# One attention kernel: the masks of a pair's maxima behind all its products, and two low parts of VectorE ahead of the ring

## The chip, the cores and the metric

The kernel runs on one core of a Trainium2 chip. The metric is the device time of one execution in microseconds. Before the change it is 1065.99 us, the median of three runs (1065.67 to 1068.83). Lower is better.

## The reference

A transformer layer on 2048 tokens of width 128. The condition vector gives six modulation rows. The input is normalised and modulated, and goes through attention with 16 heads of 64: queries and keys are rotated (rope), the scores get a linear bias by distance (ALiBi) and a causal mask, then softmax, weighted values and an output projection. A second normalisation and a mixture of eight experts with a sigmoid gate follow. What matters here, cut from the reference:

```
q = q * cos + _rotate_half(q) * sin
k = k * cos + _rotate_half(k) * sin
scores = jnp.einsum('bhqd,bhkd->bhqk', q, k) / jnp.sqrt(jnp.float32(f))
scores = scores + alibi[None]
scores = jnp.where(causal == 0, -1000000000.0, scores)
weights = jax.nn.softmax(scores, axis=-1)
attn = jnp.einsum('bhqk,bhkd->bhqd', weights, v)
```

## The kernel before

All operands that need more than half precision are split into a high and a low part, and products are summed over the parts. After a prologue (normalisation, values of all heads, the first heads' queries and keys) the program goes through 16 slots, one for each head, and ends with the output projection and the experts.

In a slot each engine runs its own loop `for p in range(NPAIR)` over 18 pairs of score strips. A strip is 128 keys by up to 512 queries, held with the keys on the partitions. In pair p of head h TensorE does, in this order:

1. what the ring holds for this pair. The ring is three PSUM banks (`ring(k)`, `NR = 3`), taken in turn by 39 entries a head: 34 banks of row maxima of the next head (`max_bank`), one turn of the maxima (`turn_maxima`) and four blocks of the projection of queries and keys three heads ahead (`project`). An entry waits in `ring_free` until the entry three before it was taken by VectorE. Pair 0 has banks 0 to 2, pair 2 banks 6 and 7, pair 3 banks 8 to 10, pair 6 banks 16 to 18, pair 7 banks 19 and 20, pair 8 banks 21 to 23, pair 9 banks 24 to 26, pair 10 banks 27 and 28, pair 11 banks 29 to 31 and then projection 0, pair 12 banks 32 and 33, pair 13 the turn, pairs 14, 15 and 17 projections 1, 2 and 3;
2. the scores of pair p + 3 (`score`), whose PSUM banks must have been exponentiated;
3. the weighing of the two strips of pair p with the values (`weigh`), narrow matmuls that wait for the strip's low part.

A bank of maxima on the diagonal needs the causal mask. It is added by a matmul of a bf16 unit matrix with a bf16 mask (line 1174), behind the fp32r products of that bank (line 1169). Masked are banks 0, 1, 6, 7, 8, 17, 18, 31, 32 and 33. Pairs 0, 1, 3, 4, 9, 10, 16 and 17 have masked scores (line 1202).

VectorE in pair p does the normalisation of a finished block of queries (lines 633 and 640), then what the ring holds (the reduction of a bank to maxima, line 613; the negation of the turned maxima, line 624; the rotation of a projected block, lines 589 and 592), the maximum over all banks in pair 12 (line 618), its share of the low parts of pair p + 1 (line 480, `weights_low`), and a low block of queries and keys (line 603) in four of the pairs. GpSimd takes the other low parts and the sum of a rotated block (line 1013), in pairs 13, 14, 15 and 17. Of the pairs 0, 3, 8, 14, 16 and 17 VectorE has the low part of the odd strip (1, 7, 17, 29, 33, 35); all others are GpSimd's, but in the last head, where VectorE has every odd one. ScalarE exponentiates the pair p + 2 twice, once to fp16 (line 877) and once to fp32 (line 878). SyncE issues the DMAs that place the parts of queries and keys; none of its calls is touched.

The order on each engine is written out by hand in these loops; waits are on semaphores that count.

Of the kernel before, what the change touches and what calls it, by code (L numbers as in the profile page):

```python
# [16 lines left out]
D = 128  # L17
# [56 lines left out]
        MAXES.append([(_q + 1 - TPB, TB * (_a - 1), 2 * P, 0, True), (_q + 1, TB * _a, 2 * P, 2 * P, True)])  # L74
NM = len(MAXES)

NR = 3
# [38 lines left out]


PARTED = [2 * p in BLOCK_END for p in range(NPAIR)]  # L120

# [105 lines left out]
def low_by(h, j):  # L227

    return LOW_BY[h.pair * 2 + h.par == H - 1][j]
# [7 lines left out]
def wait(engine, semaphore, value):  # L237

    if value > 0:
        engine.wait_ge(semaphore, value)  # L240


def build(nc, x, c_col, wmod, cossin, ext, consts, wqk, bqk, wv, bv, wout, bout,
          wg, bg, w1, b1, w2, b2, out):
    ctx = ExitStack()
    with ctx:
# [6 lines left out]
        def sem(name):  # L253
            return ctx.enter_context(nc.semaphore(name))
# [146 lines left out]
        s_qk = sem("rope_sum")  # L401
        s_hi = sem("qk_high_part")
        s_lo = sem("qk_low_part")
        s_mm = sem("max_bank_scored")
        s_red = sem("max_bank_reduced")
        s_m = sem("row_maxima")
        s_mt = sem("row_maxima_turned")
# [56 lines left out]
        def index(h):  # L464

            return h.pair * 2 + h.par
# [16 lines left out]
        def ring(k):  # L483
            return psB[:, 1 + (k % NR), :]
# [18 lines left out]
        def _(dve):  # L503
# [101 lines left out]

            def reduce_bank(g, k):
                m = RING[k][1]
                wait(dve, s_mm, g.count(NM, m + 1))
                if m == 0:

                    wait(dve, s_m, g.count(1, 0))
                for qt, k0, w, col, _ in MAXES[m]:
                    red = dve.tensor_reduce(mxp[:, qt, k0 // TB:k0 // TB + 1], ring(k)[:, col:col + w], AX.X, ALU.max)  # L613
                red.then_inc(s_red, 1)
# [47 lines left out]
            def output_weights(step):  # L662
# [12 lines left out]
                elif step > 2:  # L675
# [3 lines left out]
                                      ring(1)[:, 0:D].unsqueeze(1).to_broadcast([P, HALF, D]),  # L679
                                      ALU.add).then_inc(s_x2, 1)  # L680

            def slot(h, attend, maximum, placing, projecting):
                for p in range(NPAIR):
                    if attend:
                        for b in range(NB - 1):
                            if BLOCK_END[b] // 2 + (not PARTED[BLOCK_END[b] // 2]) == p:
                                normalise(h, b)
                    for k in RING_AT[p] if index(h) or p >= AHEAD else ():
                        kind, n = RING[k]
                        if kind == "max" and maximum:  # L690
                            reduce_bank(h.plus(1), k)
                        elif kind == "turn" and maximum:
                            negate(h.plus(1), k)
                        elif kind == "proj" and projecting:
# [3 lines left out]
                    for j in (2 * (p + LOW_LEAD), 2 * (p + LOW_LEAD) + 1):  # L698
                        if attend and j < NS and low_by(h, j) == 0:
                            weights_low(dve, h, j)  # L700
                        elif maximum and j >= NS and low_by(h.plus(1), j - NS) == 0:
                            weights_low(dve, h.plus(1), j - NS)
# [422 lines left out]
        def _(pe):  # L1125
# [32 lines left out]
                else:  # L1158
                    wait(pe, s_rope, of.plus(3).count(ROPES, 3 * i + 3))

            def max_bank(g, k):
# [5 lines left out]
                first = True  # L1167
                for qt, k0, w, col, diagonal in MAXES[m]:
                    mm = pe.matmul(ring(k)[:, col:col + w], Qx[0:KA, g.par, qt * P:(qt + 1) * P],  # L1169
                                   Kx[0:KA, g.par, k0:k0 + w], start=first, stop=True, skip_group_check=True)  # L1170
                    first = False
# [10 lines left out]
            def score(h, p):  # L1182
                if p == 0:
                    wait(pe, s_kq[h.par], h.turns(KQ))
                    wait(pe, s_mrow[h.par], h.turns(16))
                wait(pe, s_exp, h.count(NPAIR, p - 1))
                for j in (2 * p, 2 * p + 1):
                    bank = psA[:, 2 * (p % 2) + j % 2, :]
                    first = True
                    for kt, q0, w, col in STRIPS[j][1]:  # L1190
                        k = slice(kt * P, (kt + 1) * P)
                        o = bank[:, col:col + w]
                        pe.matmul(o, Kx[0:KM, h.par, k], Qx[0:KM, h.par, q0:q0 + w], start=first, stop=False,  # L1193
                                  skip_group_check=True)
                        first = False
                        mm = pe.matmul(o, Kl[:, h.par, k], Ql[:, h.par, q0:q0 + w], start=False, stop=True,  # L1196
                                       skip_group_check=True)
                for j in (2 * p, 2 * p + 1):
# [5 lines left out]
                mm.then_inc(s_sc, 1)  # L1204

            def weigh(h, j):
                b, segments = STRIPS[j]
# [20 lines left out]
                                       skip_group_check=True)  # L1228
                mm.then_inc(s_pv, 1)

            def slot(h, attend, maximum, placing, projecting):
                for p in range(NPAIR):
                    if attend and PARTED[p]:
                        weigh(h, 2 * p)
                    for k in RING_AT[p] if index(h) or p >= AHEAD else ():
                        kind, n = RING[k]
                        if kind == "max" and maximum:
                            ring_free(h, k, projecting, placing and index(h) > 0)
                            max_bank(h.plus(1), k)
                        elif kind == "turn" and maximum:  # L1240
                            ring_free(h, k, projecting, placing and index(h) > 0)
                            turn_maxima(h.plus(1), k)
                        elif kind == "proj" and projecting:
                            ring_free(h, k, projecting, placing and index(h) > 0)
                            project(h.plus(3), n, ring(k))
                    if not maximum and p == OUTPUT_AT[0]:

                        pe.wait_ge(s_neg, ALL["neg"])
                        pe.wait_ge(s_ld_wo, 16)
                        pe.wait_ge(s_ld, 16 * len(late_loads))  # L1250
                        for c in range(8):
                            mm = pe.matmul(ring(0)[0:1, 0:D], bvc[:, c:c + 1], wo_f[:, c * D:(c + 1) * D],
                                           start=(c == 0), stop=(c == 7))
                        mm.then_inc(s_bvo, 1)
                    if not maximum and p == OUTPUT_AT[2]:
                        pe.wait_ge(s_brow, 2)
                        pe.matmul(ring(1)[:, 0:D], ones[0:1, :], brow[:, 1, :], start=True, stop=True).then_inc(s_bias, 1)
                    if attend:
                        if p + SCORE_LEAD < NPAIR:
                            score(h, p + SCORE_LEAD)  # L1260
                        elif maximum:
                            score(h.plus(1), p + SCORE_LEAD - NPAIR)
                        if not PARTED[p]:
                            weigh(h, 2 * p)
                        weigh(h, 2 * p + 1)
                if maximum and not attend:
                    for p in range(SCORE_LEAD):
                        score(h.plus(1), p)


            def bound_values():
                pe.wait_ge(s_v0, mark["bound"])
# [428 lines left out]
```

## Time and profile before

| | |
|---|---|
| median of three runs | 1065.99 us |
| profiled execution | 1066.27 us |
| its span | 1064.5 us |
| TensorE matmul busy | 1007.2 us, 95% |
| VectorE busy | 915.8 us, 86% |
| ScalarE busy | 791.6 us, 74% |
| GpSimd busy | 741.6 us, 70% |
| chain that ended last | PE 47%, POOL 27%, issue 15%, DVE 7% |

Shares are of the span, over all stages. The slots run from 107 to 821 us of it. Matmuls are pipelined, and the duration shown of one is longer than its place in the stream: for TensorE read the distances between starts. "x3" is a row of three instructions merged, with the time from the first start to the last end; what stands in square brackets is the idle time of that engine before the row and what ended it.

### The profile page before, as it was taken

How to read it: one execution, taken by the hardware profiler on the slowest of the kernel's cores; microseconds unless marked ns; L12 is line 12 of the kernel's file. 1: busy time of each engine (PE TensorE's matmuls, PEld its weight loads, DVE VectorE, ACT ScalarE, POOL GpSimd, SP SyncE). 2: the span in 40 equal slices, each digit the busy share in tenths (PEclk: the TensorE clock that was granted, in tenths of full speed). 3: DMA queues.
4: the chain of work that ended last, by engine and by line, in shares of the span. 5: the costliest groups of instructions: out<-in, count | busy, mean ns of one | idle time of the engine just before them, and what ended most of it. 6: DMA issues, size and time to landing. Idle time of an engine off the chain costs nothing.

```text
span 1064.5 us, 26710 instructions
## 1 busy us (share of the span) xinstructions
PE 1007.2 (95%) x10372; PEld 793.5 (75%) x10372; DVE 915.8 (86%) x1547; ACT 791.6 (74%) x992; POOL 741.6 (70%) x620
## 2 busy tenths in 40 slices
PE   4688999999999999999999999999999988999997
PEld 2455777887778787777887778787887856878776
DVE  7877799999999999999999999997757667888887
ACT  4474877778787877877778787877788677888885
POOL 3366889989899998989989899997778682000000
PEclk9896999999999999999999999998999999999999
DMA  8387343716435362553715445362730554023100
GB/s 219 116 276 163 78 118 59 155 41 126 93 74 144 49 139 67 100 121 55 154 40 127 103 64 137 57 136 61 202 122 20 219 88 73 13 77 59 31 11 10
DMA packets 141072, 106.37 MB, mean 100 GB/s; under 512 B 112361, under 2 KB 116978, under 8 KB 140178
## 3 DMA queue, kind: packets, MB, share of 16 engines
q1 hardware_dynamic: 140946, 104.67, 42.5%
q8 instruction: 82, 1.34, 0.5%
q14 instruction: 44, 0.36, 0.1%
HBM read 36.28 MB, written 17.89 MB: 51 GB/s over the span
## 4 chain that ended last, share of the span: by engine, by line
PE 47%; POOL 27%; issue 15%; DVE 7%; ACT 2%; DMA 1%; POOLq 0%; SPq 0%; DVEq 0%; ACTq 0%
POOL prob_lo L480 22%; PE psB L1169 8%; PE psA L1193 5%; PE psA L1196 5%; POOL qk L1013 3%; PE psB L1223 3%; PE psB L1225 3%; PE psA L1403 3%; PE psB L1227 3%; PE psB L1419 3%; PE psB L1421 2%; PE psA L1405 2%; PE psA L1404 2%; PE psB L1420 2%; DVE mxp L613 2%
## 5 line engine op out<-in xcount | busy, mean ns | idle before, releaser
L480 POOL TENSOR_TENSOR prob_lo<-prob,prob_hi 128x512 f16<-128x512 f32 x468 | 552.5, 1205 | 67.4 <-ACT prob L878 63.6
L877 ACT ACTIVATE prob_hi<-psA 128x1024 f16<-128x1024 f32 (+1 forms) x288 | 281.9, 979 | 156.7 <-PE psA L1196 84.2
L613 DVE TENSOR_REDUCE mxp<-psB 128x1 f32<-128x512 f32 (+3 forms) x640 | 347.7, 600 | 22.6 <-PE psB L1174 11.2
L878 ACT ACTIVATE prob<-psA 128x1024 f32<-128x1024 f32 (+1 forms) x288 | 280.7, 975 | 0.0
L1193 PE MATMUL psA<-Qx,Kx 69*128 69x512 f32 (+3 forms) x640 | 241.6, 382 | 3.0 <-ACT prob L878 2.2
L1223 PEld LDWEIGHTS psB<-v,prob_hi 128*128 128x128 f16 x2176 | 201.1, 96 | 57.6 <-issue 27.5
L1223 PE MATMUL psB<-v,prob_hi 128*128 128x65 f16 x2176 | 235.9, 194 | 8.2 <-POOL prob_lo L480 6.5
L1225 PE MATMUL psB<-v,prob_hi 128*128 128x64 f16 x2176 | 234.8, 196 | 0.0
L1227 PE MATMUL psB<-v,prob_lo 128*128 128x65 f16 x2176 | 233.1, 192 | 0.0
L1196 PE MATMUL psA<-Ql,Kl 128*128 128x512 f32 (+3 forms) x640 | 230.6, 371 | 0.0
L1169 PE MATMUL psB<-Kx,Qx 68*128 68x512 f32 (+3 forms) x640 | 207.5, 414 | 4.9 <-DVE mxp L613 3.4
L1227 PEld LDWEIGHTS psB<-v,prob_lo 128*128 128x128 f16 x2176 | 203.9, 99 | 0.0
L1225 PEld LDWEIGHTS psB<-v,prob_hi 128*128 128x128 f16 x2176 | 203.3, 97 | 0.0
L1193 PEld LDWEIGHTS psA<-Qx,Kx 69*128 69x128 f32 x640 | 123.0, 192 | 19.1 <-ACT prob L878 2.3
L1196 PEld LDWEIGHTS psA<-Ql,Kl 128*128 128x128 f32 x640 | 123.6, 193 | 18.2
L1169 PEld LDWEIGHTS psB<-Kx,Qx 68*128 68x128 f32 x640 | 105.2, 193 | 32.5 <-DVE mxp L613 30.9
L480 DVE TENSOR_TENSOR prob_lo<-prob,prob_hi 128x512 f16<-128x512 f32 (+1 forms) x108 | 104.5, 981 | 21.2 <-ACT prob L878 18.8
L1013 POOL TENSOR_TENSOR qk<-qk,rope_sin 128x512 f32<-128x512 f32 x56 | 92.3, 1649 | 29.6 <-DVE rope_sin L592 28.0
L970 ACT ACTIVATE qk_parts<-psA,b_sb 128x512 fp32r<-128x512 f32 x128 | 88.2, 690 | 27.5 <-PE psB L1421 27.5
L797 DVE TENSOR_TENSOR qk_parts<-prob,qk_parts 128x512 fp32r<-128x512 f32 x128 | 86.1, 702 | 13.2 <-ACT qk_parts L970 12.1
L592 DVE SCALAR_TENSOR_TENSOR rope_sin<-psB,bqk_sb,cs 64x512 f32<-64x512 f32 x112 | 84.0, 750 | 3.6
L603 DVE TENSOR_TENSOR qk_parts<-qk,qk_parts 128x512 fp32r<-128x512 f32 x60 | 73.0, 1217 | 0.0
(186 smaller groups left out, 1440.8 us busy)
## 6 DMA issues: line engine op xcount, KB each, us to landing
Kl<-qk_parts SPq DMA_DIRECT2D x128, 128.0 KB, 3.0
Ql<-qk_parts SPq DMA_DIRECT2D x64, 192.0 KB, 3.3
Kx<-qk_parts SPq DMA_DIRECT2D x64, 128.0 KB
v<-v_scratch SPq DMA_DIRECT2D x32, 256.0 KB, 5.6
att_scratch<-att SPq DMA_DIRECT2D x14, 512.0 KB, 4.1
Qx<-qk_parts SPq DMA_DIRECT2D x32, 192.0 KB
v_scratch<-prob_hi SPq DMA_DIRECT2D x16, 256.0 KB, 2.5
v_scratch<-prob_lo SPq DMA_DIRECT2D x16, 256.0 KB, 2.7
```

What stands on the lines that cost most here:

```text
L480: engine.tensor_tensor(strip(prob_lo, h, j), prob[:, j % (2 * NP), c0:c1], strip(prob_hi, h, j), ALU.subtract).then_inc(s_pl[low_by(h, j)], 1)
L613: red = dve.tensor_reduce(mxp[:, qt, k0 // TB:k0 // TB + 1], ring(k)[:, col:col + w], AX.X, ALU.max)
L877: act.activation(prob_hi[:, 2 * n:2 * n + 2, :].rearrange("p a b -> p (a b)")[:, c0:c1], scores, ACT.Exp)
L878: act.activation(prob[:, 2 * (p % NP):2 * (p % NP) + 2, :].rearrange("p a b -> p (a b)")[:, c0:c1], scores, ACT.Exp).then_inc(s_exp, 1)
L970: act.activation(hidden(qk_hi, q), unit_bank(q), ACT.Relu, bias=b1_sb[:, q % NQ:q % NQ + 1]).then_inc(s_hh, 1)
L1013: pool.tensor_tensor(qk[:, t], qk[:, t], rope_sin[:, b % 2, :], ALU.add).then_inc(s_qk, 1)
L1169: mm = pe.matmul(ring(k)[:, col:col + w], Qx[0:KA, g.par, qt * P:(qt + 1) * P], Kx[0:KA, g.par, k0:k0 + w], start=first, stop=True, skip_g ...
L1193: pe.matmul(o, Kx[0:KM, h.par, k], Qx[0:KM, h.par, q0:q0 + w], start=first, stop=False, skip_group_check=True)
L1196: mm = pe.matmul(o, Kl[:, h.par, k], Ql[:, h.par, q0:q0 + w], start=False, stop=True, skip_group_check=True)
L1223: pe.matmul(o, hi, v[:, 0:VW], start=(kt == 0 and t == 0), stop=False, skip_group_check=True)
L1225: pe.matmul(o[:, 0:DH], hi, v[:, VW:VW + DH], start=False, stop=False, skip_group_check=True)
L1227: mm = pe.matmul(o, lo, v[:, 0:VW], start=False, stop=(kt == TPB * b + min(t, 2)), skip_group_check=True)
```

## The change

TensorE issues in each pair first the products of every bank of maxima (and the turn or projection that the ring holds for the pair), then the masks of these banks, then the scores. The semaphore of a scored bank becomes two: one that counts the banks without a mask, raised by their products, and one for the masked banks, raised by their masks. The prologue still does a bank's masks right behind its products. Within a pair's scores the order stays as it was.

VectorE takes its low parts of the pair p + 1 in pairs 7 and 15 before the ring's work and no longer behind it: strip 17 ahead of the reductions of banks 19 and 20, and strip 33 ahead of the rotation of projection 2.

```
+LOWS_FIRST = (7, 15)
...
-        s_mm = sem("max_bank_scored")
+        s_mm = [sem("max_bank_scored"), sem("max_bank_masked")]
...
             def reduce_bank(g, k):
                 m = RING[k][1]
-                wait(dve, s_mm, g.count(NM, m + 1))
+                masked = MAX_MASKED[m]
+                wait(dve, s_mm[masked], g.count(MAX_MASKED.count(masked), MAX_MASKED[:m + 1].count(masked)))
...
             def slot(h, attend, maximum, placing, projecting):
                 for p in range(NPAIR):
...
+                    if p in LOWS_FIRST:
+                        lows(h, p + LOW_LEAD, attend, maximum)
                     for k in RING_AT[p] if index(h) or p >= AHEAD else ():
...
+                    if p not in LOWS_FIRST:
+                        lows(h, p + LOW_LEAD, attend, maximum)
...
+            def max_masks(k):
+                m = RING[k][1]
                 for qt, k0, w, col, diagonal in MAXES[m]:
                     if diagonal:
                         mm = pe.matmul(ring(k)[:, col + w - P:col + w], eye16[:], maskq[:], start=False, stop=True,
                                        skip_group_check=True)
-                mm.then_inc(s_mm, 1)
+                if MAX_MASKED[m]:
+                    mm.then_inc(s_mm[1], 1)
...
+            def ring_products(h, p, maximum, placing, projecting):
+                for k in RING_AT[p] if index(h) or p >= AHEAD else ():
+                    kind, n = RING[k]
+                    if kind == "max" and maximum:
+                        ring_free(h, k, projecting, placing and index(h) > 0)
+                        max_products(h.plus(1), k)
...
+                    elif kind == "proj" and projecting:
+                        ring_free(h, k, projecting, placing and index(h) > 0)
+                        project(h.plus(3), n, ring(k))
...
+                    ring_products(h, p, maximum, placing, projecting)
...
+                    if maximum and (index(h) or p >= AHEAD):
+                        for k in RING_AT[p]:
+                            if RING[k][0] == "max":
+                                max_masks(k)
+                    if scoring:
+                        score_products(scored, ahead % NPAIR)
+                        score_masks(ahead % NPAIR)
```

## Rows read from the trace of the kernel before

**Rows 1.** Windows, sixth head: its length, then busy us of each engine.
```profile
334.96:380.61 45.65, 45.17 (x579) 36.00 (x576) 43.02 (x73) 35.24 (x42) 41.77 (x36) 1.00 0.47 93
```
**Rows 2.** Timeline, pair 0, TensorE and its weight loads: start us, us, what.
```profile
334.96 0.48 PE L1169 MATMUL psB<-Kx,Qx 68*128 68x512 f32 x1
...
336.05 0.40 PE L1193 MATMUL psA<-Qx,Kx 69*128 69x512 f32 x1
...
335.27 0.10 PEld L1174 LDWEIGHTS psB<-maskq,eye 128*128 128x128 bf16 x1 [0.15 <-issue]
```
**Rows 3.** Timeline, TensorE, the start of pair 8 (banks 21 to 23).
```profile
355.26 0.94 PE L1169 MATMUL psB<-Kx,Qx 68*128 68x512 f32 x3
356.04 0.40 PE L1193 MATMUL psA<-Qx,Kx 69*128 69x512 f32 x1
```
**Rows 4.** Timeline, bank 8's masks in pair 3, VectorE's first reductions of pairs 3, 4.
```profile
343.37 0.29 PE L1174 MATMUL psB<-maskq,eye 128*128 128x128 bf16 x2
...
343.69 1.95 DVE L613 TENSOR_REDUCE mxp<-psB 128x1 f32<-128x256 f32 x4 [0.55 <-PE psB L1174]
346.21 0.69 DVE L613 TENSOR_REDUCE mxp<-psB 128x1 f32<-128x512 f32 x1 [0.57 <-PE psB L1169]
```
**Rows 5.** Timeline, VectorE and GpSimd, pairs 6 to 9.
```profile
353.12 1.32 DVE L603 TENSOR_TENSOR qk_parts<-qk,qk_parts 128x512 fp32r<-128x512 f32 x1
354.37 1.27 DVE L613 TENSOR_REDUCE mxp<-psB 128x1 f32<-128x512 f32 x2
355.56 0.85 DVE L480 TENSOR_TENSOR prob_lo<-prob,prob_hi 128x512 f16<-128x512 f32 x1
...
359.66 1.87 DVE L613 TENSOR_REDUCE mxp<-psB 128x1 f32<-128x512 f32 x3
...
352.74 1.16 POOL L480 TENSOR_TENSOR prob_lo<-prob,prob_hi 128x512 f16<-128x512 f32 x1
```
**Rows 6.** Timeline, TensorE, pair 10 (banks 27 and 28).
```profile
360.48 1.01 PE L1169 MATMUL psB<-Kx,Qx 68*128 68x512 f32 x2
361.33 0.40 PE L1193 MATMUL psA<-Qx,Kx 69*128 69x512 f32 x1
```
**Rows 7.** Timeline, TensorE and VectorE, pair 11 to the turn of the maxima.
```profile
362.66 1.18 PE L1169 MATMUL psB<-Kx,Qx 68*128 68x512 f32 x3
363.68 0.23 PE L1174 MATMUL psB<-maskq,eye 128*128 128x128 bf16 x1
363.93 0.50 PE L1145 MATMUL psB<-hTh,wh 128*128 128x512 f32 x1
...
364.73 0.39 PE L1193 MATMUL psA<-Qx,Kx 69*128 69x512 f32 x1
...
369.14 0.27 PE L1180 MATMUL psB<-eye,mx 128*16 128x128 f32 x1
...
362.00 3.07 DVE L613 TENSOR_REDUCE mxp<-psB 128x1 f32<-128x512 f32 x5
...
368.78 0.22 DVE L618 TENSOR_REDUCE mx<-mxp 128x16 f32<-128x64 f32 x1
```
**Rows 8.** Timeline, pairs 14 of this head to 0 of the next: VectorE, GpSimd, weight loads.
```profile
374.51 0.75 DVE L589 SCALAR_TENSOR_TENSOR qk<-psB,bqk_sb,cs 128x512 f32<-128x512 f32 x1 [0.21 <-PE psB L1147]
...
376.85 2.12 DVE L480 TENSOR_TENSOR prob_lo<-prob,prob_hi 128x512 f16<-128x512 f32 x2
...
374.38 1.28 POOL L1013 TENSOR_TENSOR qk<-qk,rope_sin 128x512 f32<-128x512 f32 x1 [0.94 <-DVE rope_sin L592]
...
376.90 1.79 POOL L1013 TENSOR_TENSOR qk<-qk,rope_sin 128x512 f32<-128x512 f32 x1
...
380.05 0.10 PEld L1223 LDWEIGHTS psB<-v,prob_hi 128*128 128x128 f16 x1 [0.63 <-POOL prob_lo L480]
383.82 0.10 PEld L1223 LDWEIGHTS psB<-v,prob_hi 128*128 128x128 f16 x1 [0.33 <-POOL prob_lo L480]
```

More of the change, by code:

```diff
@@ L75 @@
 NM = len(MAXES)
+MAX_MASKED = [any(g[4] for g in segments) for segments in MAXES]
+MASKED = [any(g[0] >= TPB * STRIPS[j][0] for j in (2 * p, 2 * p + 1) for g in STRIPS[j][1]) for p in range(NPAIR)]
 NR = 3
@@ L680, in output_weights, with lows @@
                                       ALU.add).then_inc(s_x2, 1)
+            def lows(h, p, attend, maximum):
+                for j in (2 * p, 2 * p + 1):
+                    if attend and j < NS and low_by(h, j) == 0:
+                        weights_low(dve, h, j)
+                    elif maximum and j >= NS and low_by(h.plus(1), j - NS) == 0:
+                        weights_low(dve, h.plus(1), j - NS)
             def slot(h, attend, maximum, placing, projecting):
@@ L697, in slot @@
                         maxima(h.plus(1))
[L698 to L702, printed above, removed]
+                    if p not in LOWS_FIRST:
+                        lows(h, p + LOW_LEAD, attend, maximum)
                     for g, b in blocks_at(LOW_AT, p, h, projecting, attend and placing):
@@ L1159, in ring_free, with max_products @@
                     wait(pe, s_rope, of.plus(3).count(ROPES, 3 * i + 3))
-            def max_bank(g, k):
+            def max_products(g, k):
                 m = RING[k][1]
@@ L1166, in max_bank @@
                     wait(pe, s_kx[g.par], g.turns(KX))
-                first = True
-                for qt, k0, w, col, diagonal in MAXES[m]:
+                for n, (qt, k0, w, col, diagonal) in enumerate(MAXES[m]):
                     mm = pe.matmul(ring(k)[:, col:col + w], Qx[0:KA, g.par, qt * P:(qt + 1) * P],
-                                   Kx[0:KA, g.par, k0:k0 + w], start=first, stop=True, skip_group_check=True)
-                    first = False
+                                   Kx[0:KA, g.par, k0:k0 + w], start=(n == 0), stop=True, skip_group_check=True)
+                if not MAX_MASKED[m]:
+                    mm.then_inc(s_mm[0], 1)
+            def max_masks(k):
+                m = RING[k][1]
                 for qt, k0, w, col, diagonal in MAXES[m]:
@@ L1175, in max_bank @@
                                        skip_group_check=True)
-                mm.then_inc(s_mm, 1)
+                if MAX_MASKED[m]:
+                    mm.then_inc(s_mm[1], 1)
+            def max_bank(g, k):
+                max_products(g, k)
+                max_masks(k)
             def turn_maxima(g, k):
@@ L1180, in turn_maxima, with score_products @@
                 pe.transpose(ring(k)[0:NT, 0:P], mx[:], eye[:]).then_inc(s_mt, 1)
-            def score(h, p):
+            def score_products(h, p, signal=True):
                 if p == 0:
@@ L1197, in score, with score_masks @@
                                        skip_group_check=True)
+                if signal and not MASKED[p]:
+                    mm.then_inc(s_sc, 1)
+            def score_masks(p, signals=1):
                 for j in (2 * p, 2 * p + 1):
@@ L1203, in score @@
                                            skip_group_check=True)
-                mm.then_inc(s_sc, 1)
+                if MASKED[p]:
+                    mm.then_inc(s_sc, signals)
+            def score(h, p):
+                score_products(h, p)
+                score_masks(p)
             def weigh(h, j):
@@ L1229, in weigh, with output_products @@
                 mm.then_inc(s_pv, 1)
+            def ring_products(h, p, maximum, placing, projecting):
[4 more added lines that the diff above has]
+                        max_products(h.plus(1), k)
+                    elif kind == "turn" and maximum:
+                        ring_free(h, k, projecting, placing and index(h) > 0)
+                        turn_maxima(h.plus(1), k)
+                    elif kind == "proj" and projecting:
+                        ring_free(h, k, projecting, placing and index(h) > 0)
+                        project(h.plus(3), n, ring(k))
+            def output_products(p):
+                if p == OUTPUT_AT[0]:
+                    pe.wait_ge(s_neg, ALL["neg"])
+                    pe.wait_ge(s_ld_wo, 16)
+                    pe.wait_ge(s_ld, 16 * len(late_loads))
+                    for c in range(8):
+                        mm = pe.matmul(ring(0)[0:1, 0:D], bvc[:, c:c + 1], wo_f[:, c * D:(c + 1) * D],
+                                       start=(c == 0), stop=(c == 7))
+                    mm.then_inc(s_bvo, 1)
+                if p == OUTPUT_AT[2]:
+                    pe.wait_ge(s_brow, 2)
+                    pe.matmul(ring(1)[:, 0:D], ones[0:1, :], brow[:, 1, :], start=True, stop=True).then_inc(s_bias, 1)
             def slot(h, attend, maximum, placing, projecting):
@@ L1234, in slot @@
                         weigh(h, 2 * p)
[L1235 to L1265, printed above, removed]
@@ L1266, in slot @@
-                if maximum and not attend:
-                    for p in range(SCORE_LEAD):
-                        score(h.plus(1), p)
+                    ahead = p + SCORE_LEAD
+                    scored = h if ahead < NPAIR else h.plus(1)
+                    scoring = ahead < NPAIR or maximum
+                    ring_products(h, p, maximum, placing, projecting)
+                    if not maximum:
+                        output_products(p)
+                    if maximum and (index(h) or p >= AHEAD):
+                        for k in RING_AT[p]:
+                            if RING[k][0] == "max":
+                                max_masks(k)
@@ L1271, in bound_values @@
+                    if scoring:
+                        score_products(scored, ahead % NPAIR)
+                        score_masks(ahead % NPAIR)
+                    if not PARTED[p]:
+                        weigh(h, 2 * p)
+                    weigh(h, 2 * p + 1)
             def bound_values():
```

## The prediction

> **What bounds the kernel now.** Read first the busy time of one stretch, the sixth of 16 heads [rows 1]. It is 45.65 us long, and heads 0 to 12 repeat it within 0.6 us; 13 of them are over half of the span. TensorE is busy 45.17 us of it, VectorE 43.02, GpSimd 41.77, ScalarE 35.24, at full clock. So TensorE looks like the bound, but a busy TensorE isn't one at its peak, and VectorE and GpSimd have 6 to 8% to spare. The second view is therefore the timeline by engine of that head: where do equal matmuls stand further apart than elsewhere? Three 512-wide products in three free banks take 355.26 to 356.04, 0.78 us: about 0.31 for the first behind narrow matmuls, then 0.235 each [rows 3]. In pair 10 two take 360.48 to 361.33, 0.85 us where 0.55 would do [rows 6]. In pair 11 three and a mask take 362.66 to 363.93, 1.27 us [rows 7]. VectorE works there without a gap: five reductions from 362.00 to 365.07, starts 0.60 apart, and the maximum over them ends at 369.00; the turn of the maxima on TensorE starts 0.14 behind it, at 369.14 [rows 7]. So from the middle of a head to pair 13 VectorE sets the time, through the ring of three banks. From pair 15 on it is the chain projection, rotation on VectorE, sum on GpSimd, low part: two weighings wait for a low part, with 0.63 and 0.33 us of idle weight queue before them, at 380.05 and 383.82 [rows 8]. Between 384 and about the fourth pair TensorE alone is the bound. That is the map: an edit counts by the stretch it falls in.
>
> **The change part by part.** Times below are of this sixth head; "late" is against the time before, at the same place.
>
> *Fewer switches from products to masks.* Pairs 0, 2, 6 and 12 hold two masked banks; one run of masks remains of two. A run costs more than its columns, since the weight load of a mask comes only with the mask: it starts at 335.27, behind 0.15 us in which nothing shown held it [rows 2]. Pair 0 takes 334.96 to 336.05, 1.09 us; its 1536 columns without masks take about 0.80 (0.78 for 1536 in three matmuls, and one more) [rows 2, 3]. So three masks in two runs cost 0.29; at 0.06 for each (two masks together show 0.29, one 0.23 [rows 4, 7]) that leaves 0.05 for each run. Bounds: 0, and 0.15, the idle shown. I take 0.05. In pair 0 it is swallowed by the wait of 0.33 at the end of that pair, in pair 6 TensorE is ahead of VectorE, and in pair 12 the turn waits for VectorE anyway; it counts in pair 2 alone: 0.05 a head. The Trainium skill (TensorE: Matmul & The Clock Gate, "Architectural detail: the array is 16× 32×32, not 1× 128×128") says that the queue of TensorE pulls weight loads ahead of matmuls in flight. By that rule a switch costs nothing and this gain would be 0; the trace does not agree for a mask behind a product, whose load came with it.
>
> *Pairs 2 and 3.* In pair 3 bank 8 is masked and comes first. Its masks now stand behind two more products, 0.47 us later. Before, VectorE was idle 0.55 us until 343.69, 0.32 after the masks began at 343.37, and again 0.57 us until 346.21, for bank 11 [rows 4]. The first mask-wait becomes longer by about 0.5, the reductions of banks 8 to 10 shift by it, and the second gap of 0.57 takes that up almost whole. Bank 13's product waits for bank 10's reduction, and comes some 0.1 us later than it would. Net of the 0.05 above: 0.06 late. Bounds: -0.05 and +0.15.
>
> *Low part of pair 8 ahead of banks 19 and 20.* Before: low block ends 354.44, reductions 19 and 20 start at 354.37 and about 354.97 and end by 355.64, the low part 355.56 to 356.41 [rows 5]. Its input is there long before: GpSimd took the other strip of that pair from 352.74, and ended it at 353.90 [rows 5]. GpSimd then waits for the next exponential. So the low part can start at 354.37, and takes some 0.7 rather than 0.85; the reductions end 0.60 later, the second at 356.25. TensorE's third product of pair 8 needs bank 20's reduction. Before, that ended at 355.64 and the product stood near 355.81; a product gated by a reduction shows its successor 0.40 behind the end of that reduction (pair 10: reduction 25 ends 360.93, successor 361.33 [rows 6], the reductions three from 359.66 at 0.60 [rows 5]). So the score of pair 11 starts at 356.65 instead of 356.04: 0.61 late. Part comes back: the waits in pairs 9 and 10 vanish, 0.08 (bank 26) and 0.30 (0.85 against 0.55 [rows 6]), 0.38 in all. Pair 11 starts 0.23 late. VectorE had no slack there, so that its reduction of bank 29 is late by the same, within 0.05. I take 0.24. Bounds: -0.16 (VectorE's saving alone, if TensorE's wait came back whole) and +0.61.
>
> *The mask of bank 31 behind projection 0.* This is the largest term. The ring of pair 11 is bank 29, 30, 31, then projection 0, and the new order issues all of these before any mask. The projection takes bank 29's place, so that it waits for that reduction. Before: the mask at 363.68, the reduction of bank 31 the fifth of five, start 362.00 + 2.39 = 364.39, when its mask was long there. After, in the same clock: reduction 29 (third, 363.20 to 363.88), the projection's first matmul at 363.93, its third ends its slot at 364.73, where the score stands now [rows 7]; there the mask goes, and the reduction starts some 0.27 later (0.32 behind the first of two masks, 0.06 apart [rows 4]): 365.00. That is 0.61 late. Everything of VectorE up to the maximum at 368.78 follows without a gap, and the turn at 369.14 waits for it [rows 7]: all 0.61 comes through. The mask itself lengthens TensorE by 0.1 where it waits anyway. Bounds: 0.45 and 0.75; it is fixed by three matmuls of an order written down, which is why I trust it. What would cover it is slack of VectorE between bank 31 and the turn, and rows 7 show none.
>
> *Low part of pair 16 ahead of projection 2's rotation.* Before, VectorE was idle 0.21 until 374.51, rotated until 376.82, and took the low parts from 376.85 [rows 8]. Now the first of them starts at 374.33, as GpSimd's sum of projection 1 becomes ready. The two exclude each other: where a low part went just ahead (376.85), the sum of 376.90 took 1.79, alone it took 1.28 (374.38) [rows 8]. So sum 1 and GpSimd's strip 32 come 0.5 later: that strip was done at about 376.8 (sum 2 follows at 376.90), now at 377.3. Its weighing starts 0.05 behind it and lasts some 0.37 (12 narrow matmuls, an estimate), so that strip 33's starts at 377.70. Before, that waited for VectorE's strip 33, the first of the two from 376.85, done near 377.55, and started near 377.60. Pair 17 starts 0.10 late, and with it projection 3, its rotation, its sum, and strip 2, for which 383.82 waits. Strip 34 (380.05) is level, since the second sum now loses less. I take +0.10; bounds -0.15 (the old wait gone and nothing else) and +0.5 (the whole exclusion). The Trainium skill (SBUF — State Buffer, "Who interferes with whom") calls this an exclusive lock on a shared port: whoever issues first keeps it for the whole instruction. The trace agrees, 1.79 against 1.28.
>
> **Sum.** 0.06 + 0.24 + 0.61 + 0.10 = 1.01 us a head; times 13 heads with a projection, 13.1. Heads 13 and 14 have none; the low part of pair 8 costs perhaps 0.4 in the two together (bounds 0 and 0.8). The last head has no maxima: 0. Together 13.5 us. The profiled execution took 1066.27 (span 1064.5), the median shown is 1065.99; on it 1079.5.
>
> **Rivals.** (a) *Only the mask of bank 31 costs*: VectorE's earlier low parts give back by better places beside GpSimd what the ring loses. For it: the low block of 353.12 took 1.32, against some 0.7 free [rows 5], so each meeting is worth 0.6. 13 x 0.5 = 6.5: 1072.5. (b) *More collisions*: the last low block, now behind the late maximum, meets GpSimd's sum, and delays negation and rotation 1 as well: 0.4 more a head, 1084.7. Against: the low block must come within the 1.3 us of that sum, and I can't place the two so closely. (c) *Faster*: the place is the switch; TensorE is 99% busy, and if each of the 59 runs removed (4 in 14 heads, 3 in the first) gives 0.08 and VectorE catches up with bank 31 before the turn, it is -4.7: 1061.3. It decides at the turn: VectorE must have 0.6 us of slack before 369.00. It shows none, so I give it little. (d) *Nothing*: gains and losses of 0.1 a head cancel, as if the turn were not on the path: 1066.
>
> **Chances.** Forecast, 1075.5 to 1083.5: 0.57. (a), 1069.5 to 1075.5: 0.16. (b), above: 0.10. (c) 0.10. (d) 0.07. No change means within 0.3%, 3.2 us, which is what this measurement can tell. Slower 0.83, same 0.07, faster 0.10. The range 1071 to 1084 leaves out (c), (d), and the ends of (a) and (b), together 2 in 10.
>
> **What would show it.** Reduction of bank 31: idle VectorE of 0.5 us ahead of it, released by a mask, in 13 heads; the turn 0.6 to 0.9 us later in its head. Reduction of the ring's products in pair 8: three take 0.78 before, some 1.4 after; those of pair 10 fall to 0.55. GpSimd's sum of projection 1 grows from 1.28 to 1.79. A head grows to 46.6 us. Wrong would be: heads of 45.6 or less, or a turn that comes no later, or projection 0 that no longer waits for bank 29.

## The result and the profile after

The changed kernel takes 1081.22 us, the median of six runs (1078.06 to 1084.69), against 1066.84 for the kernel before, measured again in six (1065.67 to 1068.83). The ratio is 1.0133, with a 95% interval of 1.0108 to 1.0159: 1.3% slower. Forecast were 1079.5 us and a range of 1071 to 1084.

The first view is the window of the sixth head of the changed kernel, with its length first, then the busy time of TensorE, its weight loads, VectorE, ScalarE and GpSimd. It answers to [rows 1].

```profile
340.31:386.92 46.61, 45.36 (x580) 35.93 (x576) 43.28 (x73) 35.15 (x42) 41.05 (x36) 1.00 0.47 95
```

The head is 0.96 us longer, 46.61 against 45.65, with the same clock and almost the same busy times. TensorE has the same work as before, only more waiting. The next views are the timelines of that head. First TensorE in pair 8, pair 10, pair 11 and at the turn; the rows answer to [rows 3, 6, 7].

```profile
360.72 1.60 PE L1180 MATMUL psB<-Kx,Qx 68*128 68x512 f32 x3
362.16 0.40 PE L1213 MATMUL psA<-Qx,Kx 69*128 69x512 f32 x1
...
366.51 0.70 PE L1180 MATMUL psB<-Kx,Qx 68*128 68x512 f32 x2
367.05 0.39 PE L1213 MATMUL psA<-Qx,Kx 69*128 69x512 f32 x1
...
368.38 0.94 PE L1180 MATMUL psB<-Kx,Qx 68*128 68x512 f32 x3
369.63 0.50 PE L1157 MATMUL psB<-hTh,wh 128*128 128x512 f32 x1 [0.32 <-DVE mxp L619]
...
370.44 0.23 PE L1189 MATMUL psB<-maskq,eye 128*128 128x128 bf16 x1
370.48 0.48 PE L1213 MATMUL psA<-Qx,Kx 69*128 69x512 f32 x1
...
375.47 0.27 PE L1200 MATMUL psB<-eye,mx 128*16 128x128 f32 x1 [0.46 <-DVE mx L624]
```

Three products of pair 8 now take 362.16 - 360.72 = 1.44 us, and 0.78 before. Two of pair 10 take 0.54, and 0.85 before. The mask of bank 31 (370.44) stands behind projection 0 (369.63), and the turn now shows a wait of its own for the maximum, 0.46 us. VectorE in the same head, answering to [rows 4, 5, 7, 8]:

```profile
346.80 1.35 DVE L619 TENSOR_REDUCE mxp<-psB 128x1 f32<-128x512 f32 x3 [0.24 <-PE psB L1189]
348.07 1.66 DVE L485 TENSOR_TENSOR prob_lo<-prob,prob_hi 128x512 f16<-128x512 f32 x1
...
358.64 1.32 DVE L608 TENSOR_TENSOR qk_parts<-qk,qk_parts 128x512 fp32r<-128x512 f32 x1
359.89 0.68 DVE L485 TENSOR_TENSOR prob_lo<-prob,prob_hi 128x512 f16<-128x512 f32 x1
360.49 3.07 DVE L619 TENSOR_REDUCE mxp<-psB 128x1 f32<-128x512 f32 x5
...
368.89 1.29 DVE L619 TENSOR_REDUCE mxp<-psB 128x1 f32<-128x512 f32 x2 [0.34 <-PE psB L1180]
370.71 0.69 DVE L619 TENSOR_REDUCE mxp<-psB 128x1 f32<-128x512 f32 x1 [0.53 <-PE psB L1189]
...
375.10 0.22 DVE L624 TENSOR_REDUCE mx<-mxp 128x16 f32<-128x64 f32 x1
```

The low part of strip 17 stands at 359.89, ahead of the reductions, and takes 0.68 where it took 0.85. Ahead of bank 31's reduction (370.71) VectorE is idle 0.53 us, and what ends that is the mask. From there to the maximum at 375.10 are 4.39 us, as before (364.39 to 368.78). Last, GpSimd and the weight loads at the end of the head, which answer to [rows 8]:

```profile
380.70 1.79 POOL L1025 TENSOR_TENSOR qk<-qk,rope_sin 128x512 f32<-128x512 f32 x1 [1.45 <-DVE rope_sin L597]
...
383.65 1.52 POOL L1025 TENSOR_TENSOR qk<-qk,rope_sin 128x512 f32<-128x512 f32 x1
...
383.66 0.10 PEld L1252 LDWEIGHTS psB<-v,prob_hi 128*128 128x128 f16 x1 [0.24 <-POOL prob_lo L485]
386.35 0.10 PEld L1252 LDWEIGHTS psB<-v,prob_hi 128*128 128x128 f16 x1 [0.51 <-POOL prob_lo L485]
387.75 0.19 PEld L1180 LDWEIGHTS psB<-Kx,Qx 68*128 68x128 f32 x1 [0.33 <-DVE rope_sin L597]
```

The sum of projection 1 takes 1.79 us instead of 1.28, and strip 32 now has a wait of its own, 0.24, for GpSimd. At 387.75 stands a wait that was not there before: the product that is fourth in the next head's pair 0, bank 2's, waits for the rotation of projection 3 to leave that bank.

How the two profiled executions differ, 1078.06 - 1066.27 = 11.8 us: the slots start 0.5 later; heads 0 to 12 take 605.06 instead of 592.57, +12.5; head 13 takes 43.93 instead of 47.18, -3.25; head 14 -0.1; the last head is level; from its end to the end of the span it is +2.2 (245.0 against 242.8). Nearly all of the -3.25 and most of the +2.2 are the clock's. These are windows of the kernel before, at its pairs 13 to 17 of head 13, and of the part behind the slots:

```profile
733.00:747.20 14.20, 12.33 (x159) 10.65 (x155) 6.21 (x14) 8.74 (x11) 9.14 (x8) 0.76 0.52 127
881.00:896.00 15.00, 11.59 (x50) 8.39 (x49) 10.96 (x20) 11.81 (x18) 5.96 (x6) 1.00 0.57 98
```

and the same places of the changed kernel:

```profile
745.50:757.00 11.50, 9.79 (x165) 8.34 (x161) 6.39 (x16) 8.96 (x11) 8.34 (x7) 1.00 0.42 95
890.00:905.00 15.00, 11.60 (x47) 9.07 (x46) 9.46 (x22) 11.63 (x18) 5.23 (x6) 0.89 0.52 108
```

The third number from the right is the granted clock of TensorE: 0.76 against 1.00 in the first pair of windows, so a part of it was at the lower level (1.2 GHz), and 1.00 against 0.89 in the second. Such stretches fall elsewhere in each execution. For what the change does, the heads are the better ruler: inside heads 1 to 12 every execution repeats itself to about a tenth of a microsecond, with three heads as exceptions, which are told with their runs below.

### The profile page after: what moved, and what is told of

Same layout as the page of the kernel before. It is cut to its first block, busy times and chain, and to the rows that moved or that the text cites. A ratio compares the mean times of both kernels' runs of the same rounds, so it can differ in the third digit from the quotient of the medians.

```text
span 1076.3 us, 26710 instructions
## 1 busy us (share of the span) xinstructions
PE 1010.8 (94%) x10372; PEld 794.2 (74%) x10372; DVE 917.8 (85%) x1547; ACT 790.2 (73%) x992; POOL 731.4 (68%) x620
## 3 DMA queue, kind: packets, MB, share of 16 engines
q8 instruction: 82, 1.34, 0.5%
## 4 chain that ended last, share of the span: by engine, by line
PE 39%; POOL 29%; issue 20%; DVE 6%; ACT 2%; SPq 2%; DMA 1%; POOLq 0%; DVEq 0%; ACTq 0%
POOL prob_lo L485 23%; PE psB L1180 5%; PE psA L1213 4%; POOL qk L1025 4%; PE psA L1216 3%; PE psA L1440 3%; PE psB L1456 2%; PE psA L1441 2%; PE psA L1442 2%; PE psB L1457 2%; PE psB L1458 2%; PE psB L1252 2%; PE psB L1254 2%; PE psB L1256 2%; DVE rope_sin L597 2%
## 5 line engine op out<-in xcount | busy, mean ns | idle before, releaser
L485 POOL TENSOR_TENSOR prob_lo<-prob,prob_hi 128x512 f16<-128x512 f32 x468 | 544.5, 1187 | 79.2 <-ACT prob L890 73.0
L1213 PE MATMUL psA<-Qx,Kx 69*128 69x512 f32 (+3 forms) x640 | 244.5, 387 | 2.7 <-ACT prob L890 1.9
L1252 PE MATMUL psB<-v,prob_hi 128*128 128x65 f16 x2176 | 233.5, 194 | 5.3 <-POOL prob_lo L485 1.2
L1254 PE MATMUL psB<-v,prob_hi 128*128 128x64 f16 x2176 | 232.4, 195 | 0.0
L1180 PE MATMUL psB<-Kx,Qx 68*128 68x512 f32 (+3 forms) x640 | 198.1, 405 | 7.8 <-DVE mxp L619 3.3
L485 DVE TENSOR_TENSOR prob_lo<-prob,prob_hi 128x512 f16<-128x512 f32 (+1 forms) x108 | 97.5, 906 | 20.8 <-ACT prob L890 15.3
L1025 POOL TENSOR_TENSOR qk<-qk,rope_sin 128x512 f32<-128x512 f32 x56 | 89.3, 1595 | 37.9 <-DVE rope_sin L597 37.3
L608 DVE TENSOR_TENSOR qk_parts<-qk,qk_parts 128x512 fp32r<-128x512 f32 x60 | 81.2, 1354 | 0.0
```

Source lines behind the costliest of these rows:

```text
L485: engine.tensor_tensor(strip(prob_lo, h, j), prob[:, j % (2 * NP), c0:c1], strip(prob_hi, h, j), ALU.subtract).then_inc(s_pl[low_by(h, j)], 1)
L1025: pool.tensor_tensor(qk[:, t], qk[:, t], rope_sin[:, b % 2, :], ALU.add).then_inc(s_qk, 1)
L1252: pe.matmul(o, hi, v[:, 0:VW], start=(kt == 0 and t == 0), stop=False, skip_group_check=True)
L1254: pe.matmul(o[:, 0:DH], hi, v[:, VW:VW + DH], start=False, stop=False, skip_group_check=True)
```

## The experiments

Each is written in the changed kernel, with its two semaphores. Where no mask stands behind the products of its pair and `LOWS_FIRST` is empty, the orders are those of the kernel before; that is what "the kernel before" means in the expectations. Each is timed against the kernel before. Beside the time stands the length of a head, the median of heads 1 to 12 in the profiled execution (45.62 us before, 46.59 after). In the short diffs, against the changed kernel, `DEFERRED[n]` says which banks' masks stand behind the products of their pair, and all others follow their bank at once:

```
                         max_products(h.plus(1), k)
+                        if not DEFERRED[n]:
+                            max_masks(k)
...
-                            if RING[k][0] == "max":
+                            if RING[k][0] == "max" and DEFERRED[RING[k][1]]:
```

**Bank 31's mask alone.**

```
+DEFERRED = [m == 31 for m in range(NM)]
-LOWS_FIRST = (7, 15)
+LOWS_FIRST = ()
```

> The kernel before, with one thing of the change: bank 31's mask stands behind projection 0. Theory (the order of three matmuls sets when VectorE may go on, and VectorE has no slack up to the turn): in each of the 13 heads with a projection VectorE is idle about 0.6 us ahead of bank 31's reduction and the turn comes 0.6 us later: 13 x 0.61 = +7.9 us. Rival (VectorE catches up before the turn, and the new kernel is slower by its low parts and its ring): within 1.5 us of before.

Measured: 1073.07 us (1071.97 to 1074.81) against 1067.43; ratio 1.0058 (1.0041 to 1.0074). The head is 46.27 us, +0.65. VectorE of this kernel in the sixth head:

```profile
364.36 2.47 DVE L620 TENSOR_REDUCE mxp<-psB 128x1 f32<-128x512 f32 x4
367.36 0.69 DVE L620 TENSOR_REDUCE mxp<-psB 128x1 f32<-128x512 f32 x1 [0.53 <-PE psB L1190]
367.97 0.74 DVE L595 SCALAR_TENSOR_TENSOR qk<-psB,bqk_sb,cs 128x512 f32<-128x512 f32 x1
...
371.75 0.22 DVE L625 TENSOR_REDUCE mx<-mxp 128x16 f32<-128x64 f32 x1
```

Four reductions without a gap, then 0.53 of nothing, then the fifth; before, all five stood in one row, 3.07 us [rows 7]. The time to the maximum is again 4.39. VectorE does not catch up; the rival falls. The median rose by 5.6 and the heads 0 to 12 of the profiled execution by 8.0: its head 13 was 3.0 shorter than that of before, with the clock as above.

**All masks but bank 31's.** `DEFERRED = [m != 31 ...]`, `LOWS_FIRST = ()`.

> The kernel before, with all masks behind the products of their pair but bank 31's, which stays ahead of projection 0; low parts as before. Theory: pair 2 gains 0.05 to 0.08 us, pair 4 loses 0.12 since bank 8 is released later, the other pairs are hidden: about +0.06 a head, +0.8 us in all (-1 to +2). Rival (each removed run of masks pays on a TensorE that is 99% busy): -3 to -5 us.

Measured: 1067.56 us against 1067.43; ratio 0.9998 (0.9986 to 1.001). The head is 45.62, unchanged in the median. By pairs, as the distance on TensorE from the start of one pair to the next: pair 2 -0.08, pair 4 +0.12, pair 6 -0.08, pair 8 +0.07, pair 9 -0.09, pairs 11 and 12 together +0.04. So four of the six pairs with masks gain nothing, and the gains of the other two are given back two pairs on. The rival, that each removed run pays on a busy TensorE, would have been seen as 0.3 us a head, and falls.

Two of the twelve heads, the third and the fifth, are not at the median: they take 46.29 and 46.27 us. One head of the next run is the same, the third, with 46.89 against 46.23. In all three it is pair 4 that is longer, by 0.64 to 0.68 us, and VectorE's low part of strip 7 that took longer just before. These are its rows in the third and the fourth head of this run, and between them, in the third, the low part that GpSimd has next behind the one under way:

```profile
206.45 2.33 DVE L486 TENSOR_TENSOR prob_lo<-prob,prob_hi 128x512 f16<-128x512 f32 x1
...
207.54 0.69 POOL L486 TENSOR_TENSOR prob_lo<-prob,prob_hi 128x256 f16<-128x256 f32 x1
...
252.75 1.66 DVE L486 TENSOR_TENSOR prob_lo<-prob,prob_hi 128x512 f16<-128x512 f32 x1
```

The low part starts 7.64 and 7.65 us into its head, and takes 2.33 us or 1.66. In the third head GpSimd's half strip at 207.54 goes ahead of it, 0.69 us; in the fourth the half strip takes 1.14, so there it is GpSimd that waits.

**The edit of the masks alone.** The change with `LOWS_FIRST = ()`.

> The kernel before with the whole edit of the masks, and VectorE's low parts as before. Theory: the sum of the two parts, 0.61 + 0.06 a head, +8.7 us; the low part of VectorE that was not moved gives nothing back. Rival (the two halves of the change help each other, the early low parts make room for the late mask): clearly more than +10 us here, since the early low parts are missing.

Measured: 1074.08 us (1072.66 to 1078.51); ratio 1.0069 (1.0044 to 1.0094), +7.4 us by the ratio, and a head of 46.23, +0.60. Its parts gave +0.65 and -0.01. The rival, clearly more than +10 us, falls: the low parts left where they were cost nothing more.

**The low parts alone.** The change with `DEFERRED = [False ...]`.

> The kernel before with the masks as they were, and VectorE's low parts of pairs 8 and 16 ahead of the ring. Theory: third product of pair 8 0.6 us late, of which 0.38 comes back in pairs 9 and 10, and +0.10 at pair 17: 0.34 a head, +4.4 us. Rival (the earlier low parts only fill idle time, and the slowing is the masks' alone): -1 to +1 us.

Measured: 1070.65 us (1068.65 to 1071.17); ratio 1.0029 (1.0017 to 1.0041), +3.1 us by the ratio, and a head of 45.92, +0.29. The rival, at most +1 us, falls. By pairs: pair 8 +0.60, pair 9 -0.10, pair 10 -0.31, pair 11 -0.01, which leaves +0.18 of the forecast 0.24; pair 16 +0.11, pair 17 -0.12, pair 0 +0.12, which is the forecast +0.10.

**Bank 31's mask back in its place, in the changed kernel.** `DEFERRED = [m != 31 ...]`, `LOWS_FIRST = (7, 15)`.

> The changed kernel with one thing taken back: bank 31's mask again ahead of projection 0. Theory (the parts add, since each sits in a stretch of its own on the path): 0.61 to 0.65 us a head back of 0.96, so that +4 us over the kernel before remain, which are the low parts'. Rival (the parts feed each other: with the ring of pair 8 late, VectorE has slack ahead of bank 31, so that taking the mask back saves less): +7 us or more remain.

Measured: 1070.01 us (1068.5 to 1074.03); ratio 1.0026 (1.0013 to 1.004), and a head of 46.00. So 0.59 of 0.96 us go with this one mask, and 0.37 remain. The low parts alone gave +0.29 and the other masks alone -0.01, so the parts add but for 0.09. That is pair 9: each of the two edits alone takes the same 0.1 us of waiting out of it (-0.10 and -0.09), and together they take it out once (-0.10). The rival, +7 us or more, falls.

**Which bank makes pair 4 longer.** The figures of the expectations for pairs 2 and 4 come from the trace of all masks but bank 31's; what the two kernels test is which bank is behind them. One run each: `DEFERRED = [m in (6, 7) ...]` and `DEFERRED = [m == 8 ...]`, both with `LOWS_FIRST = ()`.

> The kernel before, with the masks behind the products in pair 2 alone. Read in the trace, not in the time. Theory: pair 2 is 0.08 us shorter, and yet pair 4 is 0.12 longer, because bank 6 is released 0.25 later, VectorE's low part of strip 7 then comes behind the start of a low part of GpSimd instead of ahead of its end, and takes 1.67 instead of 0.78. Rival (the prediction's account: the 0.12 is bank 8's, released later in pair 3): pair 4 unchanged here.

> The kernel before, with the mask of bank 8 behind the products of banks 9 and 10 and nothing else. Theory: VectorE's reduction of bank 8 starts 0.4 to 0.5 us later and the gap ahead of bank 11 takes that up: pair 4 within 0.05 us. Rival (the prediction's account): pair 4 is 0.1 us longer.

Measured: with pair 2's masks, pair 2 is 0.08 shorter and pair 4 0.12 longer (1067.56 us in one run). With bank 8's, pair 4 is 0.03 longer (1068.10 us in one run). VectorE in the first of them, with GpSimd's low part that meets its own:

```profile
342.02 1.35 DVE L620 TENSOR_REDUCE mxp<-psB 128x1 f32<-128x512 f32 x3 [0.24 <-PE psB L1190]
343.29 1.65 DVE L486 TENSOR_TENSOR prob_lo<-prob,prob_hi 128x512 f16<-128x512 f32 x1
344.86 1.34 DVE L620 TENSOR_REDUCE mxp<-psB 128x1 f32<-128x256 f32 x3
...
343.23 1.15 POOL L486 TENSOR_TENSOR prob_lo<-prob,prob_hi 128x512 f16<-128x512 f32 x1
```

the same two low parts in the kernel before:

```profile
342.36 0.79 DVE L480 TENSOR_TENSOR prob_lo<-prob,prob_hi 128x512 f16<-128x512 f32 x1
...
342.56 1.60 POOL L480 TENSOR_TENSOR prob_lo<-prob,prob_hi 128x512 f16<-128x512 f32 x1
```

and VectorE in the second:

```profile
343.52 0.76 DVE L486 TENSOR_TENSOR prob_lo<-prob,prob_hi 128x512 f16<-128x512 f32 x1
345.32 1.35 DVE L620 TENSOR_REDUCE mxp<-psB 128x1 f32<-128x256 f32 x3 [1.04 <-PE psB L1190]
```

A wait of 0.24 for bank 6's mask shifts the low part of strip 7 against GpSimd's, and it takes 1.65 instead of the 0.76 to 0.79 that it takes before and in the second kernel. Before, VectorE's started 0.20 ahead of GpSimd's, and GpSimd's took 1.60; now it starts 0.06 behind, and GpSimd's takes 1.15. Bank 8's own wait grows from 0.55 [rows 4] to 1.04 and costs next to nothing. So it is bank 6.

**VectorE's low part of pair 8 given to GpSimd.** If VectorE bounds that stretch, the remedy is to take the instruction away, not to move it.

```
-LOWS_FIRST = (7, 15)
+DEFERRED = [False for m in range(NM)]
+LOWS_FIRST = ()
...
-LOW_PAIRS = (0, 3, 8, 14, 16, 17)
+LOW_PAIRS = (0, 3, 14, 16, 17)
```

> The kernel before with VectorE's low part of pair 8 given to GpSimd instead of moved. Theory (VectorE alone sets the time from the fifth pair to the turn, and each 0.1 us taken from it there shortens the head): VectorE loses an instruction that took it 0.83 us, TensorE's waits in pairs 9 to 12 shrink, the turn comes 0.5 to 0.8 us earlier in its head: -0.5 to -0.7 a head, -6 to -9 us. Rival (GpSimd, with 1.16 us more, becomes late with its low parts, and exponentials and weighings wait for it): no gain, -1 to +3 us.

Measured: 1058.03 us (1057.58 to 1058.96) against 1067.71; ratio 0.9914 (0.99 to 0.9929). That is 9.2 us faster than before by the ratio, and faster than both kernels. The head is 45.21, -0.41: pair 9 -0.10, pair 10 -0.31, nothing elsewhere. Its window, and VectorE and TensorE in pair 11:

```profile
331.71:376.89 45.18, 44.51 (x580) 36.07 (x576) 41.68 (x72) 35.26 (x42) 42.83 (x37) 1.00 0.49 98
...
359.50 1.89 DVE L620 TENSOR_REDUCE mxp<-psB 128x1 f32<-128x512 f32 x3 [0.33 <-PE psB L1181]
...
357.12 0.70 PE L1181 MATMUL psB<-Kx,Qx 68*128 68x512 f32 x2
357.66 0.40 PE L1214 MATMUL psA<-Qx,Kx 69*128 69x512 f32 x1
...
360.24 0.50 PE L1158 MATMUL psB<-hTh,wh 128*128 128x512 f32 x1 [0.25 <-DVE mxp L620]
```

VectorE is busy 1.34 us less than in the sixth head before, GpSimd 1.06 more. VectorE now waits for TensorE ahead of bank 29 (0.33), and TensorE for VectorE only behind it. That is why 0.41 and not the expected 0.5 to 0.7 came: the bound passed to TensorE's stream as soon as its waits in pairs 9 and 10 were gone. Only 5.5 us of the gain are shown to be the edit's, those of heads 0 to 12. The profiled executions differ by 8.7 us; the rest is head 13, 3.6 shorter, with the clock at the lower level in the one and not in the other, 1.2 before the slots and 1.7 the other way behind them. So the time came out at the upper end of the forecast gain, and the head, from which that was forecast, below its range.

**GpSimd's sums of projections 2 and 3 one pair later.** The two waits of [rows 8] stand behind low parts that follow a sum.

```
-SUM_AT = [13, 14, 15, 17]
+SUM_AT = [13, 14, 16, 18]
...
-                    for g, b in blocks_at(SUM_AT, p, h, projecting, attend and placing):
+                    for g, b in blocks_at(SUM_AT, p, h, projecting, attend and placing and index(h) > 0):
```

All else is in the order of before (`DEFERRED = [False ...]`, `LOWS_FIRST = ()`). The second line is there because the sum of projection 3 now falls into the next slot, and the first slot has none to take over.

> The kernel before with GpSimd's sums of projections 2 and 3 one pair later, behind the low parts of strip 34 and of the next head's strips 2 and 3. Theory (from pair 15 to pair 0 the path runs through GpSimd, two weighings wait 0.35 and 0.37 us for a low part that stands behind a sum): both waits go, -0.6 to -0.7 us a head, -8 us. Rival (the path there is VectorE's rotation, and the waits only move to strip 0 or 33): -1 to +1 us.

Measured: 1081.87 us (1080.56 to 1084.54); ratio 1.014 (1.0123 to 1.0157), and a head of 46.84, +1.22. The theory fell, and so did the rival, which saw no loss. Pair 16 is 0.91 longer, pair 17 0.36 shorter, pairs 0 and 1 0.21 and 0.45 longer. VectorE, GpSimd and the weight loads in pair 16:

```profile
383.71 3.04 DVE L486 TENSOR_TENSOR prob_lo<-prob,prob_hi 128x512 f16<-128x512 f32 x2
...
382.50 2.28 POOL L486 TENSOR_TENSOR prob_lo<-prob,prob_hi 128x512 f16<-128x512 f32 x2
...
385.38 0.10 PEld L1253 LDWEIGHTS psB<-v,prob_hi 128*128 128x128 f16 x1 [1.04 <-DVE prob_lo L486]
```

GpSimd's strip 34 follows strip 32 without a gap, and is under way when VectorE comes to its strip 33 at 383.71. VectorE waits for it to end (about 384.78), and TensorE waits 1.04 us for strip 33. In pairs 0 and 1 TensorE waits in the ring for VectorE, which is later: 0.27 us for the rotation of projection 3, at 389.10, where before it had no wait, and 0.41 for a reduction, at 392.53, where before it had 0.17. Before, the sum came 0.05 behind the low part, and it was the sum that waited [rows 8]. The Trainium skill (SBUF — State Buffer, "Who interferes with whom") puts it so: "Issue order, not op shape, decides who blocks." The runs agree: the same two low parts of VectorE took 2.12 ahead of a sum, 3.04 behind a low part.

**Both at once.**

> Both of the two before at once. Theory (two separate stretches of a head, so they add): -1.1 to -1.3 us a head, -14 to -17 us against the kernel before. Rival (TensorE's own stream bounds the head soon below 45.6 us): not faster than the better of the two alone.

Measured: 1076.38 us (1076.03 to 1077.55); ratio 1.0089 (1.0072 to 1.0106), a head of 46.41. The theory's sum of two gains fell with the sums. From the head of the sums alone it is -0.43, from pairs 9 and 10: what one gains there is worth the same beside a loss elsewhere.

**The low part to GpSimd, and pair 6's masks behind its products.** `DEFERRED = [m in (17, 18) ...]`, `LOWS_FIRST = ()`, `LOW_PAIRS = (0, 3, 14, 16, 17)`.

> The kernel before with VectorE's low part of pair 8 given to GpSimd, and the masks behind the products in pair 6 alone. Theory (with VectorE relieved, TensorE's own stream sets the time up to pair 11, so a removed run of masks in pair 6 now pays): 0.075 us a head less than low8_to_gpsimd, 45.13 against 45.21, some 1 us, which the time alone can hardly tell: about 0.991 of before. Rival (what is gained in pair 6 is lost at the ring of pair 11): a head of 45.21.

Measured: 1057.93 us (1056.82 to 1061.10); ratio 0.9925 (0.991 to 0.994), a head of 45.20 against 45.21. Pair 6 is 0.08 shorter and pair 8 0.07 longer. The rival was right that it is given back, and wrong on the place, which is pair 8.

TensorE at the start of pair 8, without and with the masks of pair 6 moved:

```profile
352.02 0.94 PE L1181 MATMUL psB<-Kx,Qx 68*128 68x512 f32 x3
352.80 0.40 PE L1214 MATMUL psA<-Qx,Kx 69*128 69x512 f32 x1
...
351.99 1.01 PE L1181 MATMUL psB<-Kx,Qx 68*128 68x512 f32 x3
352.83 0.39 PE L1214 MATMUL psA<-Qx,Kx 69*128 69x512 f32 x1
```

The three products take 0.78 us and 0.84. The third takes the place of bank 20 in the ring, and VectorE's row with bank 20 starts 19.41 and 19.42 us into the head: it came no earlier, since in both kernels VectorE's rows from pair 6 to pair 9 stand without a gap. So up to pair 8 VectorE is the bound in this kernel too, and a gain of TensorE ahead of it becomes a wait.

## Why the prediction was right, and where it missed

The time and the range held, 1079.5 forecast and 1081.22 measured. By its own steps:

- *What bounds the kernel.* Right. VectorE sets the time up to the turn: an idle 0.53 us put into it came out as 0.65 a head, and 0.4 us came back when an instruction was taken out. That the end of a head hangs on the order at VectorE and GpSimd is right too, but I had not read how finely: the experiment on the sums rests on the same rows and lost 14 us.
- *Bank 31's mask behind projection 0, 0.61 a head.* Right: +0.65 alone, 0.59 as part of the whole. The wait ahead of its reduction was forecast with some 0.5 and is 0.53.
- *Low part of pair 8, 0.24.* Right in mechanism, and too large: the third product of pair 8 came 0.60 late, 0.43 came back in pairs 9 to 11 instead of 0.38, and 0.18 remained. The term's waits that come back were mis-sized.
- *Low part of pair 16, 0.10.* Right, 0.10, with pair 16, pair 17 and pair 0 as worked out. The sum of projection 1 takes 1.79. Not seen was that pair 0 waits also for the rotation of projection 3, in the ring.
- *Pairs 2 and 3, 0.06.* The size is near (-0.08 in pair 2, +0.12 in pair 4), the cause is wrong. I put the loss to bank 8, whose mask is released 0.5 later. The two kernels with one masked pair each show it to be bank 6: the low part of strip 7 meets GpSimd's. The step that failed is the one that counted only the wait and not what the shift of 0.24 does to the next instruction that shares something with GpSimd. The gain of a removed run is 0.08 rather than 0.05. What bank 8's mask costs is 0.03 in pair 4, where I had worked out some 0.1.
- *Pairs 0, 6 and 12 gain nothing.* Right in the net: pair 6 is 0.08 shorter and pair 8 0.07 longer.
- *Heads 13 and 14, +0.4 together.* Wrong for head 14, which is 0.1 shorter. Head 13 can't be told, since its clock differed.
- *The sum.* 1.01 forecast, 0.96 measured, for 12.5 us in heads 0 to 12 against 13.1. That it is so near is in part luck. Each by itself, the terms measured +0.65, +0.18, +0.10 and -0.01, 0.92 in all, where I had 0.61, 0.24, 0.10 and 0.06. The wait in pair 9, which both halves of the change remove and which can go only once, adds 0.09 that I had not seen. All the masks together cost 0.04 less than bank 31's and the others apart. The median of the runs rose by 14.4, though the heads account for 12.5. The profiled execution is the fastest of its six, and what the others lost besides is in no trace. The two slowest, of 1083.92 and 1084.69 us, have the lowest granted clock of the six over the whole execution, 0.976, but one of 1081.10 has 0.981, as high as any; that it is the clock is not shown.

Of the rivals, (a) that only bank 31's mask costs, is out by the run with the low parts alone, (c) and (d) by the run with bank 31's mask alone. (b) was partly seen: the last low block of the head does meet GpSimd's sum, 1.42 us instead of 0.68 at 375.24, but the rotation of projection 1 still starts when its projection is ready, so that it cost nothing.

## What to carry to other kernels

An order written out for one engine is also an order of release for the others. Before a group of small instructions is gathered behind large ones, ask for each of them who waits for it, and whether that engine has slack: here three matmuls put ahead of one 0.23 us mask cost 0.6 us in each of 13 heads, against 0.08 us that a gathered run saves at the best. When an engine bounds a stretch, to move its work within the stretch only moves the waits; giving one 0.8 us instruction to an engine with room there made each of these heads 0.41 us shorter, 5.5 us in all. The median fell by more, and only that part is shown to be the instruction's.

## What the runs showed of the hardware

Shifts of a few hundredths of a microsecond decide which of two engines waits where VectorE's and GpSimd's operations from SBUF exclude each other. The same low part of strip 7 took 0.79 or 1.65 us, after a shift of 0.24; a sum 1.28 or 1.79. Inside one execution, with starts 0.01 us apart in their heads, it took 1.66 or 2.33, since in the second case GpSimd's next one went ahead of it too. In the timeline the waiting one does not show as idle, only as long.

```profile
375.24 1.42 DVE L608 TENSOR_TENSOR qk_parts<-qk,qk_parts 128x512 fp32r<-128x512 f32 x1
```

That is such a row of the changed kernel, the last low block of the sixth head; the group's mean would hide it among those of 0.68.

A stretch of lower clock in head 13 made the profiled executions before and after differ by 3.3 us there. Over all thirteen kernels, pairs 13 to 17 of that head took 10.9 to 11.1 us in the six executions with a granted clock of 1.00 there, 12.6 in the four with 0.86, and 13.8 to 14.1 in the three with 0.75 or 0.76. With a change of this size, the length of a steady head is a sharper measure than the time of the whole.
